# Expert blocks 0 and 1 hold one pair's tokens each, and pair 0 goes first

### Which function is being tuned?

```python
def gnn(x, adj, ...):                       # per batch: T = 256 tokens, H = 128
    h = relu(einsum('ts,bsh->bth', adj, x @ Wg0 + bg0))
    h = relu(einsum('ts,bsh->bth', adj, h @ Wg1 + bg1))
    for p in 1, 2, 3, 4:                    # LSTM p over windows of p tokens
        wins = h[:, :T // p * p].reshape(B * (T // p), p, H)
        last = lstm_last(Wih[p-1], Whh[p-1], bih[p-1], bhh[p-1], wins)
        h[:, arange(T // p) * p + p - 1] = last   # LSTM p+1 reads these
    return h
def ffn(x, ...):                            # one of E = 32 experts a token, D = 128, HE = 32
    idx = argmax(x @ router_w.T + router_b)
    return relu(relu(x @ W1[idx] + b1[idx]) @ W2[idx] + b2[idx])
x = x + gnn(layernorm(x), ...)
x = x + ffn(layernorm(x), ...)
```

### What was edited?

The token order puts into block 0 all tokens of pair 0 that are final after LSTM 1 or 2 (85 + 85 + 86), and into block 1 those of pair 1. GpSimd makes the residual rows with six additions for each block in place of 4 and 12, 12 instead of 16 in all. Loads come in another order: rows of batch 3, the biases of the experts and the weights of LSTM 3 and 4 later, the weights of LSTM 1 and 2 and xT earlier. The lists put streams 0 and 1 ahead of 2 and 3, Et0 behind H51, and Ex0, El0 and the first expert products behind X60; the low parts ew0 to ew3 and of the even rows (ev1) go from VectorE to GpSimd.

```diff
@@ -143,16 +143,16 @@
 
 def token_order():
 
-    order = [(b, 6 * a + 4 * c) for b in range(GB) for a in range(32) for c in range(2)]
-    for b in range(GB):
-        order += [(b, 6 * a + 4 * c) for a in range(32, 42) for c in range(2)] + [(b, 252)]
+    order = []
     for u in range(GB // PAIR):
         bs = range(PAIR * u, PAIR * u + PAIR)
+        for b in bs:
+            order += [(b, 6 * a + 4 * c) for a in range(42) for c in range(2)] + [(b, 252)]
         order += [(b, 12 * a + 1 + 8 * c) for a in range(21) for c in range(2) for b in bs] + [(b, 253) for b in bs]
     for p in (3, 4):
         order += [(b, t) for t in range(T) if final_after(t) == p for b in range(GB)]
     assert len(set(order)) == TOK == NBLOCK * BLOCK
-    assert all(final_after(t) == 1 for _, t in order[:BLOCK]) and all(final_after(t) <= 2 for _, t in order[:2 * BLOCK])
+    assert all(final_after(t) <= 2 and b // PAIR == n // BLOCK for n, (b, t) in enumerate(order[:2 * BLOCK]))
     return order
 
 
@@ -169,22 +169,22 @@
 
 ORDER = {
     "PE":
-        "warm fi26 fi26 wc fi26 t0 fi26 fi26 fi26 fi26 bb fi26 t1 w0 t2 w1 t3 y0 w2 y1 w3 z0 z1 y3 a0 z3 a1 a3 y2 X30 z2 "
-        "X10 a2 X00 X20 X40 X50 Et0 X41 H41 X51 Ex0 H51 El0 Ew00 Ew01 X60 Eo0 X61 Et1 Eb00 Eb01 H61 Eb02 Ex1 X62 El1 H62 "
-        "Eq00 Eo1 Eq01 Eb03 Eb10 X63 Et2 Eb11 X64 H64 Eq02 Eq03 Ex2 X65 El2 H65 Eb12 X66 Eq10 H66 Eb13 Eo2 Eq11 Eq12 Eb20 "
-        "Et3 Eq13 Eb21 Eb22 Eq20 Ex3 Eb23 Eq21 El3 Ew30 Eq22 Ew31 Eo3 Eq23 Eb30 Eb31 Eb32 Eb33 Eq30 Eq31 Eq32 Eq33",
+        "warm t0 wc fi26 fi26 fi26 w0 fi26 bb t1 fi26 t2 fi26 w1 w2 fi26 y1 fi26 y0 z1 t3 y2 a1 z2 w3 z0 X10 a0 y3 a2 z3 "
+        "X00 a3 X20 X30 X40 X50 X41 H41 X51 H51 Et0 X60 Ex0 X61 El0 H61 Ew01 Ew00 Eo0 X62 Et1 Eb00 Eb01 H62 Eb02 Ex1 Eq00 "
+        "Eq01 El1 Eb03 Eq02 Eo1 X63 Et2 Eb10 X64 H64 Eq03 Ex2 X65 Eb11 H65 Eb12 El2 Eq10 X66 H66 Eq11 Eo2 Eb13 Eq12 Eb20 "
+        "Et3 Eq13 Eb21 Eb22 Ex3 Eq20 Eb23 El3 Eq21 Eq22 Ew31 Eo3 Ew30 Eq23 Eb30 Eb31 Eb32 Eb33 Eq30 Eq31 Eq32 Eq33",
     "ACT":
-        "loads table t0 wc bb t1 t2 y0 t3 y1 lw0 ew0 y3 ew1 a1 a3 a0 ew2 y2 G30 G10 a2 T30 G00 T10 T00 G20 T20 lw3 G40 "
-        "T40 ev0 G50 T50 G41 eb T41 Ex0 lw5 G51 lw4 T51 G60 T60 Eo0 Em00 Em01 G61 Ex1 lw6 T61 Em02 G62 Eo1 T62 Em03 Em10 "
-        "G63 T63 ew3 G64 Ex2 T64 Em11 G65 Em12 T65 G66 Em13 Eo2 T66 Em20 Em21 Em22 Ex3 Em23 Eo3 Em30 Em31 Em32 Em33",
+        "loads table t0 wc t1 t2 bb y1 lw0 t3 y2 y0 a1 ew0 ew1 G10 a0 ew2 y3 lw4 a2 lw3 T10 G00 a3 T00 G20 G30 T20 T30 "
+        "G40 ev0 ew3 T40 G50 T50 G41 lw6 T41 G51 T51 lw5 eb G60 Ex0 T60 G61 Eo0 T61 Em00 Em01 G62 Ex1 Em02 T62 Em03 Eo1 "
+        "G63 T63 Em10 G64 Ex2 T64 Em11 G65 T65 Em12 G66 Eo2 T66 Em13 Em20 Em21 Em22 Ex3 Em23 Eo3 Em30 Em31 Em32 Em33",
     "DVE":
-        "ls0 ls1 w0 ls3 w1 ls2 w3 eb0 z0 z1 ew0 z3 w2 lw0 eb1 a1 a3 eb2 a0 ew2 z2 C30 ew1 C10 a2 C00 K10 K30 K00 C20 K20 "
-        "eb3 lw3 C40 eb4 K40 Es0 C50 En0 K50 C41 ev1 K41 Ex0 b1 L41 C51 Ep0 Eg0 K51 L51 Ec0 Er0 Eh0 lw4 C60 lw5 K60 Es1 "
-        "L60 Em00 Em01 En1 C61 Ex1 K61 Ep1 L61 Eg1 Ec1 Em02 Er1 Eh1 C62 lw6 K62 L62 Em03 C63 Es2 K63 L63 ew3 Em10 En2 C64 "
-        "Ex2 K64 Ef0 L64 Ep2 Eg2 Em11 C65 K65 L65 Ec2 Em12 Er2 Eh2 C66 Em13 K66 L66 Es3 Em20 Ef1 En3 Em21 Em22 Ex3 Em23 "
-        "Ep3 Eg3 Ec3 Er3 Eh3 Em30 Ef2 Em31 Em32 Em33 Ef3",
+        "ls1 ls0 w1 ls2 w0 ls3 w2 z1 eb0 lw0 a1 z0 w3 eb1 z2 a0 C10 eb2 z3 a2 C00 eb3 a3 K00 K10 C20 C30 eb4 K20 K30 C40 "
+        "lw4 K40 C50 K50 C41 lw3 K41 L41 C51 Es0 K51 L51 En0 b1 C60 lw6 Ex0 K60 L60 Ep0 Eg0 Ec0 Er0 Eh0 C61 lw5 K61 Es1 "
+        "L61 Em00 Em01 En1 C62 Ex1 Em02 Ep1 Eg1 Ec1 Er1 Eh1 K62 L62 Em03 C63 Es2 K63 L63 En2 Em10 C64 Ex2 K64 L64 Ef0 "
+        "Em11 C65 Ep2 K65 L65 Eg2 Ec2 Em12 Er2 Eh2 C66 K66 L66 Em13 Es3 Em20 Ef1 En3 Em21 Ex3 Em22 Ep3 Eg3 Ec3 Er3 Eh3 "
+        "Em23 Em30 Ef2 Em31 Em32 Em33 Ef3",
     "Pool":
-        "const lp0 mask lp1 lp3 gbias lp2 e20 e11 e13 e10 e12 p0 e30 e23 e21 e22 e31 p1 e4 p2 p3",
+        "const lp1 lp0 lp2 mask gbias lp3 ew1 ew2 ev1 ew3 e10 e11 e30 p0 ew0 e13 e12 e31 p1 e4 p2 p3",
 }
 
 
@@ -380,24 +380,31 @@
         def _(sp):
             x_v = x_nat_d.rearrange("s (j d) -> s j d", d=P)
             lw_v = lstm_w_d.rearrange("h (j g) -> h j g", g=4 * P)
-            for u in range(GB):
+
+            def rows(u):
                 j = slice(u * KT, u * KT + KT)
                 sp.dma_start(x_nat[:, j, :], x_v[:, j, :]).then_inc(x_loaded[u], 16)
-                if u == 0:
-                    sp.dma_start(gw_raw[:, 0:P], gnn_w_d[:, 0:P]).then_inc(wg0_loaded, 16)
-                    sp.dma_start(adj_raw[:, :], adjT_d).then_inc(adj_loaded, 16)
-                elif u == 2:
-                    sp.dma_start(gw_raw[:, P:2 * P], gnn_w_d[:, P:2 * P]).then_inc(gw_loaded, 16)
-            sp.dma_start(lb_raw[:, :, :], lstm_b_d.rearrange("h (a g) -> h a g", a=2)).then_inc(lb_loaded, 16)
-            sp.dma_start(eb_raw[:, :], expert_b_d).then_inc(eb_loaded, 16)
-            for p in range(1, MP + 1):
+
+            def lstm_weights(p):
                 j = slice(max(0, 2 * p - 3), 2 * p - 1)
                 sp.dma_start(lw_raw[:, j, :], lw_v[:, j, :]).then_inc(lw_loaded[p - 1], 16)
-                if p == 1:
-                    sp.dma_start(ew_raw[:, 0:W2_AT], expert_w_d[:, 0:W2_AT]).then_inc(ew_loaded[0], 16)
-                elif p == 2:
-                    sp.dma_start(ew_raw[:, W2_AT:R_AT + E], expert_w_d[:, W2_AT:R_AT + E]).then_inc(ew_loaded[1], 16)
-                    sp.dma_start(xT[:, :], xT_d).then_inc(xT_loaded, 16)
+
+            rows(0)
+            sp.dma_start(gw_raw[:, 0:P], gnn_w_d[:, 0:P]).then_inc(wg0_loaded, 16)
+            sp.dma_start(adj_raw[:, :], adjT_d).then_inc(adj_loaded, 16)
+            rows(1)
+            sp.dma_start(gw_raw[:, P:2 * P], gnn_w_d[:, P:2 * P]).then_inc(gw_loaded, 16)
+            rows(2)
+            sp.dma_start(lb_raw[:, :, :], lstm_b_d.rearrange("h (a g) -> h a g", a=2)).then_inc(lb_loaded, 16)
+            lstm_weights(1)
+            rows(3)
+            lstm_weights(2)
+            sp.dma_start(eb_raw[:, :], expert_b_d).then_inc(eb_loaded, 16)
+            sp.dma_start(ew_raw[:, 0:W2_AT], expert_w_d[:, 0:W2_AT]).then_inc(ew_loaded[0], 16)
+            sp.dma_start(xT[:, :], xT_d).then_inc(xT_loaded, 16)
+            sp.dma_start(ew_raw[:, W2_AT:R_AT + E], expert_w_d[:, W2_AT:R_AT + E]).then_inc(ew_loaded[1], 16)
+            lstm_weights(3)
+            lstm_weights(4)
 
             for k in range(NBLOCK):
                 sp.wait_ge(out_ready, k + 1)
@@ -466,29 +473,24 @@
 
             def x2_final_p1(b):
 
+                u, n = b // PAIR, b % PAIR
+                at = u * BLOCK + 85 * n
                 pool.wait_ge(hf_ready[b], 1)
                 pool.wait_ge(xT_loaded, 16)
-                main = hp[:, b, 0, 0:96].rearrange("p (a c) -> p a c", c=3)[:, :, 0:3:2]
-                add_x(0, 64 * b, 64, main, lambda v: v.rearrange("p (a c) -> p a c", c=2))
-
-            def x2_more_p1(b):
-
-                at = BLOCK + 21 * b
-                pool.wait_ge(hf_ready[b], 1)
+                main = hp[:, b, 0, 0:126].rearrange("p (a c) -> p a c", c=3)[:, :, 0:3:2]
+                add_x(u, at, 84, main, lambda v: v.rearrange("p (a c) -> p a c", c=2))
+                add_x(u, at + 84, 1, hp[:, b, 0, 126:127])
+
+            def x2_final_p2(u):
+
+                pool.wait_ge(hf_ready[PAIR0 + u], 2)
                 pool.wait_ge(xT_loaded, 16)
-                main = hp[:, b, 0, 96:126].rearrange("p (a c) -> p a c", c=3)[:, :, 0:3:2]
-                add_x(1, at, 20, main, lambda v: v.rearrange("p (a c) -> p a c", c=2))
-                add_x(1, at + 20, 1, hp[:, b, 0, 126:127])
-
-            def x2_final_p2(u):
-
-                pool.wait_ge(hf_ready[PAIR0 + u], 2)
                 h = h_of_p2[:, u, :]
-                at = BLOCK + 21 * GB + 86 * u
+                at = u * BLOCK + 170
                 by_batch = h.rearrange("p (b w) -> p b w", b=PAIR)
                 main = by_batch[:, :, 0:126].rearrange("p b (a c) -> p a c b", c=6)[:, :, 0:5:4, :]
-                add_x(1, at, 84, main, lambda v: v.rearrange("p (a c b) -> p a c b", c=2, b=PAIR))
-                add_x(1, at + 84, PAIR, by_batch[:, :, 126])
+                add_x(u, at, 84, main, lambda v: v.rearrange("p (a c b) -> p a c b", c=2, b=PAIR))
+                add_x(u, at + 84, PAIR, by_batch[:, :, 126])
 
             def x2_final_p3():
 
```

More of the change, by code:

```diff
@@ L315, in gnn_lstm_moe @@
         N_WARM = 6
-        X2T_PIECES = [4, 12, 2, 1]
+        X2T_PIECES = [6, 6, 2, 1]
         def in_tokens(hb, k, i, s):
@@ L467, in x2_final_p1 @@
             def x2_final_p1(b):
+                u, n = b // PAIR, b % PAIR
+                at = u * BLOCK + 85 * n
                 pool.wait_ge(hf_ready[b], 1)
                 pool.wait_ge(xT_loaded, 16)
-                main = hp[:, b, 0, 0:96].rearrange("p (a c) -> p a c", c=3)[:, :, 0:3:2]
```

(20 more changed lines are left out.)

### Where does the old version spend its time?

How to read it: one execution, slowest core, us unless ns; L and a number is a source line. 1 busy time by engine, 2 the same in 40 slices (tenths; PEclk the granted TensorE clock), 3 DMA queues, 4 the chain that set the end, 5 groups by cost and what they waited for, 6 DMA issues and landing times.

```text
span 91.5 us, 1766 instructions; the slowest of 8 cores (90.2 to 91.5 us)
## 1 busy us (share of the span) xinstructions
PE 84.5 (92%) x588; PEld 75.5 (82%) x588; DVE 64.9 (71%) x182; ACT 51.5 (56%) x121; POOL 18.2 (20%) x54
## 2 busy tenths in 40 slices
PE   4999999999669999969999999999999999999980
PEld 1487898899647887868999998999999999999970
DVE  0302946887557689999998997888859979580920
ACT  4123274298978999709496576647181924405600
POOL 6573250000054301930310005300000003000000
PEclk9999999999999999999999999999999999999999
DMA  1988999930000000000000000000100001000101
GB/s 38 159 226 103 265 306 327 367 149 7 0 0 4 4 0 0 4 0 0 7 0 0 0 0 0 7 0 0 57 0 4 7 0 57 0 0 0 61 4 57
DMA packets 2859, 5.07 MB, mean 55 GB/s; under 512 B 449, under 2 KB 1826, under 8 KB 2850
## 3 DMA queue, kind: packets, MB, share of 16 engines
q1 hardware_dynamic: 2848, 4.96, 19.5%
q10 hardware_dynamic: 2, 0.00, 0.0%
HBM read 4.43 MB, written 0.52 MB: 54 GB/s over the span
## 4 chain that ended last, share of the span: by engine, by line
PE 72%; DVE 16%; ACT 6%; issue 2%; POOL 2%; DVEq 0%; POOLq 0%
PE bank L538 10%; PE bank L539 10%; PE bank L540 10%; PE bank L556 8%; PE bank L634 5%; ACT gact L865 3%; PE bank L765 3%; PE bank L551 3%; PE bank L546 3%; PE bank L688 2%; PE bank L689 2%; PE bank L582 2%; PE bank L591 2%; DVE hb_lo L916 2%; PE bank L699 2%
## 5 line engine op out<-in xcount | busy, mean ns | idle before, releaser
L865 ACT ACTIVATE gact<-bank,gbias 128x256 f32<-128x256 f32 (+1 forms) x52 | 21.7, 489 | 12.0 <-PE bank L693 8.4
L920 DVE SCALAR_TENSOR_TENSOR hm_lo<-bank,hm_hi 128x512 fp32r<-128x512 f32 x16 | 10.7, 683 | 3.0 <-ACT hm_hi L891 2.9
L891 ACT ACTIVATE hm_hi<-bank 128x512 fp32r<-128x512 f32 x16 | 9.4, 600 | 6.0 <-PE bank L540 4.3
L538 PE MATMUL bank<-xn2T_hi,ew_hi 128*128 128x256 f32 x32 | 11.2, 349 | 0.0
L538 PE MATMUL bank<-hm_hi,ew_hi 128*128 128x256 f32 x32 | 9.6, 301 | 0.0
L539 PE MATMUL bank<-xn2T_hi,ew_lo 128*128 128x256 f32 x32 | 9.0, 280 | 0.0
L539 PE MATMUL bank<-hm_hi,ew_lo 128*128 128x256 f32 x32 | 9.0, 280 | 0.0
L540 PE MATMUL bank<-hm_lo,ew_hi 128*128 128x256 f32 x32 | 9.0, 280 | 0.0
L540 PE MATMUL bank<-xn2T_lo,ew_hi 128*128 128x256 f32 x32 | 9.0, 280 | 0.0
L634 PE MATMUL bank<-hp,lw_raw 128*128 128x256 f32 x28 | 6.8, 384 | 1.7 <-DVE hp L1023 1.6
L556 PE MATMUL bank<-adj_raw,yz 128*128 128x256 f32 x32 | 7.9, 384 | 0.0
(11 more groups left out here) (133 smaller groups left out, 230.7 us busy)
## 6 DMA issues: line engine op xcount, KB each, us to landing
lw_raw<-in_lstm_w SPq DMA_DIRECT2D x3, 512.0 KB, 11.4
ew_raw<-in_expert_w SPq DMA_DIRECT2D x1, 528.0 KB, 10.0
x_nat<-in_x_nat SPq DMA_DIRECT2D x4, 128.0 KB, 4.3
ew_raw<-in_expert_w SPq DMA_DIRECT2D x1, 512.0 KB, 7.3
xT<-in_xT SPq DMA_DIRECT2D x1, 512.0 KB, 10.8
out_x<-x_nat SPq DMA_DIRECT2D x4, 128.0 KB, 1.8
adj_raw<-in_adjT SPq DMA_DIRECT2D x1, 256.0 KB, 4.7
lw_raw<-in_lstm_w SPq DMA_DIRECT2D x1, 256.0 KB, 5.5
```

The lines of the kernel that those rows point to most:

```text
L538: nc.tensor.matmul(o, w_hi, r_hi, start=start, stop=False)
L865: nc.scalar.activation(gact[:, BUFFER[k], q, 0:N], gate_ps(k, i, q), ACT.Tanh if q == G_ else ACT.Sigmoid, bias=gbias[:, b:b + 1]).then_in ...
L891: nc.scalar.activation(hm_hi[i % NHM][:, :], mid_bank(k, j)[:, :], ACT.Relu).then_inc(hm_hi_ready, 1)
L920: return nc.vector.scalar_tensor_tensor(out=dst, in0=src, scalar=0.0, in1=hi.bitcast(F32), op0=ALU.max, op1=ALU.subtract)
```

### How fast was the old version?

| what | value |
|---|---|
| median time, 3 runs | 93.4 us (93.31 to 93.54) |
| the profiled execution | 93.34 us, span 91.5 us on its slowest core |
| TensorE (PE) busy | 84.5 us, 92% |
| VectorE (DVE), ScalarE (ACT), GpSimd (POOL) busy | 64.9, 51.5, 18.2 us |
| PE busy in 20-25, 25-30, 30-35, 35-40, 40-45 us | 4.40, 3.88, 5.00, 4.02, 4.86 us of 5 |
| ACT busy in 20-25, 25-30, 30-35, 35-40 us | 4.72, 4.17, 4.67, 3.34 us of 5 |
| pair 1's hb_hi in the chain | 38.84 us, for 0.43 us |

### Did it help?

Change in run time: +3.8%.

The changed kernel takes 96.9 us (96.82 to 96.98) against 93.4 us before: 1.0376 of the time, interval 1.0359 to 1.0392, so 3.5 us more. The prediction was 93.0 us, within 91.8 and 94.4 us.

What follows compares the result with a forecast made beforehand. TensorE, nearly always busy, was taken as the bound, its idle time up to about 40 us moving the end. Terms -0.3 - 0.3 + 0.35 - 0.15 = -0.4 us gave 93.0 us, range 91.8 to 94.4 us.

Steps and rivals of the forecast that it cites:

- The first stop: TensorE's 1.6 us wait before pair 0's LSTM 2: covered, 1.3 us back at pair 1's; net gain 0.3 us, 0.3 us around it.
- The second stop: TensorE's 1.0 us wait for hb_hi before LSTM 3: idle about 1.7 us for 1.35 us, a loss of 0.35 us.
- the 1.35 us: Idle time before LSTM 3 in the old kernel, as the prediction set it against about 1.7 us in the new order.
- The sum: Idle time won or lost up to about 40 us moves the end; no long TensorE stop behind; -0.4 us in all.
- GpSimd's work: Subtractions moved off VectorE, 2.7 us of expert ones, should shorten its replies and gain 0.15 us.
- The counter-case: ScalarE replies late before pair 0's tanh; H41 and LSTM 3 wait 1.2 us more, 94.2 us; slower overall 0.34.

### Why was the prediction wrong?

The changed kernel took 96.9 us against 93.4 us, 3.5 us more, where 93.0 us was forecast. Its main cause is that block 0 now holds tokens that are final only after LSTM 2. Its router and first expert products can no longer fill TensorE's wait for LSTM 3's first input, and stand behind it. With the old blocks and the old places put back, and the changed loads, pair order and GpSimd work kept, the kernel took 94.3 us, 2.6 us less. With the late places alone put into the kernel before, old tokens and all, it took 97.9 us, so the places are what costs. The new tokens force them: in the changed kernel LSTM 3's input is ready at 37.97 us and block 0's normalized rows at 39.63 us.

- **The first stop, before pair 0's LSTM 2: the gain was not there.** The prediction took 1.6 us of wait away by putting pair 0's products first, gave 1.3 us back before pair 1's, and won 0.3 us more around it, 0.6 us in all. The wait of 1.6 us became one of 1.4 us, a new one of 0.2 us came in 10 to 15 us, and up to 35 us core 2's TensorE lost under 0.1 us of idle time. With the new loads, the new pair order and three low parts on GpSimd, and the rest as before, the kernel took 93.7 us, 0.3% more than before (interval 0.16% to 0.5%).
- **The second stop, before LSTM 3: the term was mis-sized, and this is the step that failed.** The mechanism was named: the router and expert products move behind LSTM 3's first products. The idle time was put at 1.7 us for 1.35 us, a loss of 0.35 us. TensorE's idle time in 35 to 40 us went from 0.98 to 2.35 us, a loss of 1.4 us. Two figures were off. No row has the 1.35 us; the wait before was 1.0 us, and against it the prediction's own 1.7 us is a loss of 0.7 us, which leaves next to nothing of its gain. And LSTM 3's input was to come 0.8 us sooner after the last product of pair 1's LSTM 2, as other ScalarE work ahead of the gates moves away. From the end of that product to LSTM 3's first it was 3.1 us and is 2.8 us, 0.3 us less: ScalarE's gates began 1.19 us after that product did and now begin 1.06 us after, with ScalarE idle for 0.45 us ahead of them until TensorE gives them their input, so its other work was hardly in the way. The wait of 0.7 us for block 0's own residual rows, which is new, only splits this time: with it cut to 0.2 us the next one was 2.1 us in place of 1.7 us.
- **The sum stopped at LSTM 3.** It held that behind it TensorE has no long stop. The new order has some: in 55 to 60 us TensorE's idle time went from 0.14 to 0.61 us, and in 75 to 80 us from none to 0.39 us. That is 0.9 us more. With the 1.4 us it makes nearly all of the 2.4 us by which core 2, at full clock in both, got longer (93.9 against 91.5 us); TensorE's busy time stayed at 84.4 and 84.5 us.
- **The clock was not in the sum.** Granted clock was full throughout before, and was taken as given. Behind the two waits of 0.7 and 1.6 us, the slowest core had a mean granted clock of 0.68 in 40 to 45 us, a mixture of the levels 1.2 and 2.4 GHz. From LSTM 3's first product to the end it took 56.5 us, where the cores at full clock took 55.5 to 55.7 us. Six products on zeros in the wait, which feed nothing, brought the time to 95.8 us, 1.1 us less. The Trainium skill's page "TensorE: Matmul & The Clock Gate", section "Part 1: The HAM clock gate", says that the throttled state is the default and that activity releases it; by that rule the fills should hold the clock, and the runs agree.
- **GpSimd's work had the wrong sign.** It was to shorten VectorE's replies by 0.15 us. The subtractions were shorter than estimated, 1.3 to 1.5 us for 512 elements where 2 us was put. But products of VectorE took 0.95 and 1.48 us in place of 0.42 us beside them. In the changed kernel this was hidden: with two of the five low parts back on VectorE it took 96.7 us, not apart from 96.9 us. With the old blocks the same move took the kernel from 94.3 to 93.7 us, so there the hold-up cost 0.6 us.

The counter-case named a time of 94.2 us, by ScalarE's replies coming late for two products. It pointed to the right side. But H41, TensorE's product with the state in LSTM 2 of pair 0, did not wait at all, and LSTM 3's longer wait came from what no longer stands in it and not from a later reply.

Put back one after the other, the parts add up: 2.6 us by blocks and places (about 1 us of it is the clock), 0.6 us by GpSimd's two subtractions once these blocks are back, and 0.3 us by the loads, the pair order and the other low parts, 3.5 us in all. In another sequence the shares would differ, as the subtractions moved first gave 0.2 us, which is not clear of noise. Of the 3.7 us more that a core at full clock spends behind LSTM 3's first product, the moved products (about 2.1 us, 36.51 to 38.65 us before), the small transposition (0.2 us) and 0.9 us of new waits give some 3.2 us; the rest isn't assigned.

### What carries over to other kernels?

Work that is ready early is worth most where a dependent chain leaves the matrix engine idle. Before changing what a block holds, ask when its last input is final and which wait it fills; here making it ready after one more LSTM, with the places that follow from that, cost 2.6 us, though TensorE got no more work. Add up the idle time of the engine to the end of the kernel, not to the next wait alone, and count what a new hole can do to the clock on the slowest core. Don't put long GpSimd operations beside a chain of short VectorE ones without looking at each: here two products of 0.42 us ended only after GpSimd's subtractions of 1.5 us did.

### What was not expected of the hardware?

In the cases seen, a VectorE product with two SBUF inputs that meets a long GpSimd operation ends about 0.3 us after that one does: 29.95 against 29.66 us and 31.35 against 31.08 us in the changed kernel, and 34.75 against 34.47 us with the old blocks. So GpSimd is not free capacity: 3.0 us of subtractions on it cost VectorE 1.6 us in two products.

The clock fell on some cores only, in the same program and with the same waits: on core 5 and not on core 2 of one execution, with 2.35 us of idle time in 35 to 40 us on both. What decides between them isn't shown here. Since the time is that of the slowest of eight cores, one core is enough.
